# Moving one layer-norm step of an attention pipeline from VectorE to GpSimd, and its consumers behind other work

## Chip, cores and metric

The kernel runs on one core of a Trainium2 chip, in float32. The metric is the device time of the whole program in microseconds (us). It was run three times.

## What is computed

Two layers, one after the other, on x of shape (128 sequences, 64 steps, 256 features). The change touches the first only, a linear attention block with a FiLM output:

```python
xn = layernorm(x) * norm_scale + norm_bias
q, k, v = xn @ Wq + bq, xn @ Wk + bk, xn @ Wv + bv      # 16 heads of 16
k = where(mask, -inf, k); v = where(mask, 0, v)
q = softmax(q, axis=-1)            # over the 16 features of a head
k = softmax(k, axis=2)             # over the 64 steps
attn = einsum('bhse,bhsd->bhed', k, v)
y = einsum('bhtd,bhed->bhte', q, attn)
h = layernorm(y) * (1 + scale) + shift     # scale, shift: from the conditioning
x = x + silu(h) @ film_out_W + film_out_b
```

The second layer (a state-space scan over the 64 steps, with its own layer norm, projections, gate and residual) reads this x and follows when the first is over.

## The kernel before

The kernel is one program with a separate instruction list for each engine: TensorE (PE), VectorE (DVE), ScalarE (ACT), GpSimd (POOL) and SyncE (SP, which issues the loads and stores). An engine runs its list strictly in the order written; between engines there are only counting semaphores. Three helpers write the waits: `later(engine, s, k)` waits until step `s` has been done for tile `k`; `reuse(engine, s, k, slots)` waits until the buffer that tile `k` is to use, one of `slots`, has been released by step `s`; `apart` adds an instruction that only keeps two waits apart.

The first layer works on 64 tiles of 128 rows (two sequences each). It is a software pipeline of eight stages, written out by `attention_iterations`: there are 71 iterations j, and in iteration j stage s works on tile j - s. So all stages are present for j from 7 to 63. The stages that matter here:

- stage 0: statistics of the row (`row_stats`, then `row_meanvar` into `mv`), both on DVE.
- stage 1: POOL turns the variance into `rstd` (two small instructions, L1046 and L1048, for all three layer norms of the iteration at once). DVE forms `xn = (x - mean) * rstd` (L1358). PE transposes `xn` in two blocks (L1150) into the PSUM bank `b_xT`. ACT copies it out with scale and bias as `xnT` (L1207), which has two slots.
- stage 2: PE multiplies `xnT` by the key weights (L1132) and by the query and value weights (L1142). DVE adds key bias and mask (L1346), takes the maximum of k (L1368), adds the bias of q and v (L1379), subtracts the maximum of k (L1382, here called kk), takes the maximum of q (L1385) and subtracts it (L1394, `qe`). ACT takes the exponentials of k (L1214) and of q (L1223) and copies the masked v to `vt` (L1226).
- stage 3: sums and reciprocals on DVE (L1332 to L1340), k normalised on POOL (L1056), k and q transposed on PE (L1168, L1171), copied by ACT as `kq` (L1219).
- stage 4: the product of v and k on PE in two halves (L1115), masked on DVE as `attnT` (L1363); y on PE (L1158), scaled on DVE as `yt` (L1389), its statistics on DVE.
- stage 5: `yn` on POOL (L1036), transposed on PE (L1187), FiLM and a tanh on ACT (L1235 `fu`, L1239 `fth`).
- stage 6: `fs` on DVE (L1374), the output projection on PE (L1179), `x1` on DVE (L1401) and its statistics (L1312, L1319).
- stage 7: `xh`, the layer norm of `x1`, on POOL (L1036), then stored.

`yn` has one buffer and `yt` one: DVE's `yt` for tile k waits until POOL has read the one of tile k - 1 (`reuse(ve, S["y_norm"], k4, 1)`), which POOL does in the same iteration.

The order within an iteration is the order written for each engine. PE: first half of the stage-4 product, key product, second half, query and value product, transposes of `xn`, y, transposes of k and q, output projection, transposes of `yn`. ACT: `xnT`, exponential of k, `kq`, exponential of q, `vt`, `fu`, `fth`. POOL: `rstd`, k normalised, `yn`, `xh`, the mask (`mneg`, L1072), bias added to x (`xt`, L1078). DVE: L1332, L1335, L1337, L1340, L1346, statistics of x, `xn`, `attnT`, L1368, mean and variance of x, `fs`, L1379, L1382, L1385, `yt`, `qe`, `x1`, statistics of y and `x1`, their means and variances.

The second layer starts on each engine when all rows of the first have been stored (`attention_over`).

Of the kernel before, what the change touches and what calls it, by code (L numbers as in the profile page):

```python
# [19 lines left out]
ALU = mybir.AluOpType  # L20
ACT = mybir.ActivationFunctionType
# [4 lines left out]
P = 128  # L26
# [4 lines left out]
FB = D // P  # L31
# [19 lines left out]
XRING = 10  # L51
# [6 lines left out]
def build(nc, x, cond, itok, mask, norm_scale, norm_bias, Wq, bq, Wk, bk, Wv, bv,  # L58
# [10 lines left out]
    with ExitStack() as ctx:  # L69
# [7 lines left out]
        ident = sb("ident", [P, P])  # L77
# [12 lines left out]
        ns_col, nb_col, bk_col, fns_col, fnb_col = (col[:, 12 + 2 * i:14 + 2 * i] for i in range(5))  # L90
# [7 lines left out]
        xt = sb("xt", [P, XRING, D], attn_mem)  # L98
# [26 lines left out]
        mv = sb("mv", [P, 3, 2, 2], attn_mem)  # L125
# [82 lines left out]
        def apart(eng):  # L208


            eng.sem_inc(s_apart, 1)

        def later(eng, s, tile, need=1):

            eng.wait_ge(s, tile + need)

        def reuse(eng, s, tile, slots):

            if tile >= slots:
                eng.wait_ge(s, tile + (1 - slots))  # L220
# [796 lines left out]
        @block.gpsimd  # L1017
        def _(gp):
            gp.memset(ident[:, :], 0.0).then_inc(s_pool, 1)
            gp.memset(head_mask[:, :, :], 1.0).then_inc(s_pool, 1)  # L1020
            gp.memset(half_pow[:, :], -0.5).then_inc(s_pool, 1)
            gp.memset(ones_row[:, :], 1.0).then_inc(s_pool, 1)
            gp.wait_ge(s_pool, 4)
            gp.affine_select(out=ident[:, :], in_=ident[:, :], compare_op=ALU.not_equal, fill=1.0, base=0,
                             pattern=[[-1, P]], channel_multiplier=1).then_inc(s_pool, 1)
            hm = head_mask[:, :, :].rearrange("p a (g c) -> p a g c", c=DH)
            gp.affine_select(out=hm, in_=hm, compare_op=ALU.is_ge, fill=0.0, base=0,
                             pattern=[[0, 4], [-DH, P // DH], [0, DH]], channel_multiplier=1).then_inc(s_pool, 1)
            gp.wait_ge(s_pool, 6)
            gp.affine_select(out=hm, in_=hm, compare_op=ALU.is_ge, fill=0.0, base=DH - 1,  # L1030
                             pattern=[[0, 4], [DH, P // DH], [0, DH]], channel_multiplier=-1).then_inc(s_pool, 1)
            gp.wait_ge(s_pool, 7)

            def normalise(dst, src, norm, slot, done):

                gp.tensor_scalar(dst, src, mv[:, norm, slot, 0:1], rstd[:, norm, slot, 0:1],  # L1036
                                 ALU.subtract, ALU.mult).then_inc(S[done], 1)

            def iteration(j, stages):
                done = [n for n, stage in enumerate((1, 5, 7)) if stage in stages]  # L1040
                if done:
                    p, n = (j - 1) % 2, slice(done[0], done[-1] + 1)
                    for norm in done:
                        later(gp, S[("x_meanvar", "y_meanvar", "x1_meanvar")[norm]], j - (1, 5, 7)[norm])
                    apart(gp)
                    gp.tensor_scalar(rstd[:, n, p, 1:2], mv[:, n, p, 1:2], EPS, None, ALU.add).then_inc(S["var_plus"], 1)  # L1046
                    later(gp, S["var_plus"], j - 1)
                    gp.tensor_tensor(rstd[:, n, p, 0:1], rstd[:, n, p, 1:2],  # L1048
                                     half_pow[:, None, :].to_broadcast([P, len(done), 1]), ALU.pow)\
                        .then_inc(S["rstd_ready"], 1)  # L1050
                    later(gp, S["rstd_ready"], j - 1)
                if 3 in stages:
                    k = j - 3
                    kk = kT[:, k % 2, :, :]
                    later(gp, S["k_rec"], k)
                    gp.tensor_tensor(kk, kk, krec[:, :, None].to_broadcast([P, FB * SEQS, STEPS]), ALU.mult)\  # L1056
                        .then_inc(S["k_normed"], 1)
                if 5 in stages:
                    k = j - 5
                    reuse(gp, S["ynT_ready"], k, 1)  # L1060
                    apart(gp)
                    normalise(yn[:, :], yt[:, :], 1, k % 2, "y_norm")
                if 7 in stages:
                    k = j - 7
                    gp.wait_ge(s_xh_out[k % 2], 16 * (k // 2) + 16)
                    apart(gp)
                    normalise(xh[:, k % 2, :], x1[:, k % 2, :], 2, k % 2, "xh_ready")
                if 0 in stages:
                    gp.wait_ge(s_mk[j % MRING], 16 * (j // MRING) + 16)
                    reuse(gp, S["k_biased"], j, MRING)  # L1070
                    apart(gp)
                    gp.tensor_scalar(mneg[:, j % MRING, :], mask_bc[:, j % MRING, :], 1.0, -1e30,  # L1072
                                     ALU.is_equal, ALU.mult).then_inc(S["mneg_ready"], 1)
                if 2 in stages:
                    k = j - 2
                    x = xt[:, k % XRING, :]
                    later(gp, S["x_norm"], k)
                    gp.tensor_tensor(x, x, b_fo[:, :], ALU.add).then_inc(S["x_biased"], 1)  # L1078

            attention_iterations(gp, iteration)  # L1080
            mamba_gpsimd(gp)


        @block.tensor
        def _(pe):
# [33 lines left out]
            def iteration(j, stages):  # L1119
# [18 lines left out]
                if 2 in stages:  # L1138
# [3 lines left out]
                        mm = pe.matmul(b_qvp[:, :], xnT[:, k % 2, c, :], w_qv[:, c, :],  # L1142
                                       start=(c == 0), stop=(c == FB - 1))
                    mm.then_inc(S["qv_ready"], 1)
                if 1 in stages:
                    k = j - 1
                    later(pe, S["x_norm"], k)
                    reuse(pe, S["xnT_ready"], k, 1)
                    for c in range(FB):
                        mm = pe.transpose(b_xT[:, c * P:(c + 1) * P], xn[:, c * P:(c + 1) * P], ident[:, :])  # L1150
                    mm.then_inc(S["xT_ready"], 1)
                if 4 in stages:
                    k = j - 4
                    later(pe, S["at_masked"], k)
# [19 lines left out]
                if 6 in stages:  # L1174
                    k = j - 6
                    later(pe, S["film_act"], k)
                    reuse(pe, S["x1_ready"], k, 1)
                    for c in range(FB):
                        mm = pe.matmul(b_fo_ps[:, 0:D], fs[:, c, :], w_fo[:, c, :],  # L1179
                                       start=(c == 0), stop=(c == FB - 1))  # L1180
                    mm.then_inc(S["proj_ready"], 1)
                if 5 in stages:
                    k = j - 5
                    later(pe, S["y_norm"], k)
                    reuse(pe, S["film_in"], k, 1)
                    for c in range(FB):
                        mm = pe.transpose(b_ynT[:, c * P:(c + 1) * P], yn[:, c * P:(c + 1) * P], ident[:, :])  # L1187
                    mm.then_inc(S["ynT_ready"], 1)
# [6 lines left out]
        def _(act):  # L1195
# [3 lines left out]
            act.activation(cond_T[:, :, :].rearrange("p a b -> p (a b)"), bank[0][:, :], ACT.Copy).then_inc(s_ae, 1)  # L1199

            def iteration(j, stages):
                if 1 in stages:
                    k = j - 1
                    later(act, S["xT_ready"], k)
                    reuse(act, S["qv_ready"], k, 2)
                    for c in range(FB):
                        ins = act.activation(xnT[:, k % 2, c, :], b_xT[:, c * P:(c + 1) * P], ACT.Identity,  # L1207
                                             scale=ns_col[:, c:c + 1], bias=nb_col[:, c:c + 1])
                    ins.then_inc(S["xnT_ready"], 1)
                if 2 in stages:  # L1210
                    k = j - 2
                    later(act, S["k_shifted"], k)
# [7 lines left out]
                if 2 in stages:  # L1220
                    k = j - 2
                    later(act, S["q_shifted"], k)
                    act.activation(qe[:, k % 2, :], qe[:, k % 2, :], ACT.Exp).then_inc(S["q_exp"], 1)  # L1223
                    later(act, S["qv_biased"], k)
                    reuse(act, S["at_ready"], k, 4)
                    act.activation(vt[:, k % 4, :], qv[:, D:2 * D], ACT.Copy, scale=keep[:, k:k + 1])\  # L1226
                        .then_inc(S["v_ready"], 1)
                if 5 in stages:
                    k = j - 5
                    later(act, S["ynT_ready"], k)  # L1230
# [16 lines left out]
        def _(ve):  # L1247
# [77 lines left out]
            def iteration(j, stages):  # L1325
# [24 lines left out]
                if 0 in stages:  # L1350
                    ve.wait_ge(s_x[j % XRING], 16 * (j // XRING) + 16)
                    row_stats(xt[:, j % XRING, :], 0, j, "x_stats", "x_meanvar")
                if 1 in stages:
                    k1 = j - 1
                    later(ve, S["rstd_ready"], j - 1)
                    reuse(ve, S["xT_ready"], k1, 1)
                    apart(ve)
                    ve.tensor_scalar(xn[:, :], xt[:, k1 % XRING, :], mv[:, 0, k1 % 2, 0:1],  # L1358
                                     rstd[:, 0, k1 % 2, 0:1], ALU.subtract, ALU.mult).then_inc(S["x_norm"], 1)
                if 4 in stages:  # L1360
                    later(ve, S["at_ready"], k4)
                    reuse(ve, S["y_ready"], k4, 1)
# [83 lines left out]
```

## Time and profile before

| | |
|---|---|
| time, median of 3 runs | 2119.37 us (2119.23 to 2119.76) |
| profiled execution, its time | 2119.23 us |
| its span | 2117.5 us |
| busy, share of the span | PE 92%, DVE 90%, ACT 80%, POOL 70% |
| PE weight loads | 72% |

The span is the stretch between the first and the last instruction of the profiled execution; its time is 1.7 us more. The attention pipeline fills the stretch from about 37 to 507 us, the second layer the rest. The busy shares are means over both layers, so what the first layer is bound by is read from its own stretch. L1142 is line 1142 of the kernel.

### The profile page before, as it was taken

Reading aid. Unit: us, or ns where it says so; the run is one execution under the profiler, and the core shown is the slowest. Engines: PE = TensorE matmul, PEld = TensorE weight load, DVE = VectorE, ACT = ScalarE, POOL = GpSimd, SP = SyncE. Lnnn points to the kernel's source line nnn. Section 1 sums busy time; section 2 is a strip of 40 time slices with the busy share of each in tenths; the row PEclk is TensorE's granted clock in tenths of the full one; section 3 lists DMA queues with packets and bytes.
Section 4 is the critical chain, followed back from the end, with each engine's and each line's share of the span. In section 5 each row is a group of like instructions: output and inputs, shape, how many; then the busy total and the mean of one; then the engine's idle time right before and its main releaser. Section 6 shows DMA issues by size and latency. Waiting matters only on the chain. (4 is left out here: it accounts for less than half of the span.)

```text
span 2117.5 us, 43927 instructions
## 1 busy us (share of the span) xinstructions
PE 1944.8 (92%) x13241; PEld 1533.2 (72%) x13241; DVE 1903.4 (90%) x3692; ACT 1688.2 (80%) x3586; POOL 1480.2 (70%) x1754
## 2 busy tenths in 40 slices
PE   4999999995799999999999999999999999999860
PEld 2666666663478878787878878787887878787760
DVE  3999999994799999999999999999999999999973
ACT  1565565653899999999999999999999999999740
POOL 2688888886368678696968768696877869685420
PEclk9999999997999999999999999999999999999995
DMA  5122222211000000000000000000000000000408
GB/s 157 46 69 64 70 67 66 70 54 60 1 11 11 11 11 16 7 17 16 11 11 11 11 11 16 17 11 11 11 11 11 16 7 21 1 11 2 169 25 303
DMA packets 71548, 80.84 MB, mean 38 GB/s; under 512 B 12243, under 2 KB 63635, under 8 KB 69268
## 3 DMA queue, kind: packets, MB, share of 16 engines
q1 hardware_dynamic: 66132, 69.65, 10.3%
q10 hardware_dynamic: 5184, 8.39, 1.1%
q8 instruction: 110, 1.80, 0.4%
q14 instruction: 122, 1.00, 0.2%
HBM read 44.46 MB, written 33.55 MB: 37 GB/s over the span
## 5 line engine op out<-in xcount | busy, mean ns | idle before, releaser
L693 ACT ACTIVATE decay<-dtT,decay_rate 128x256 f32<-128x256 f32 x2048 | 863.7, 495 | 0.4
L574 PE MATMUL bank<-ident,decay 128*128 128x128 f32 x4096 | 617.7, 273 | 45.6 <-DVE state L827 20.7
L584 PEld LDWEIGHTS bank<-ident,scaled 128*128 128x128 f32 x4096 | 490.1, 142 | 213.3 <-issue 180.0
L584 PE MATMUL bank<-ident,scaled 128*128 128x128 f32 x4096 | 618.0, 274 | 0.2 <-POOL scaled L493 0.2
L574 PEld LDWEIGHTS bank<-ident,decay 128*128 128x128 f32 x4096 | 476.5, 141 | 61.7 <-ACT decay L693 51.6
L493 POOL TENSOR_SCALAR scaled<-state,bc 128x512 f32<-128x512 f32 x384 | 264.6, 697 | 209.8 <-DVE state L827 178.7
L493 POOL TENSOR_SCALAR scaled<-fresh,bc 128x512 f32<-128x512 f32 x384 | 265.3, 697 | 180.9 <-DVE fresh L827 122.7
L817 DVE TENSOR_TENSOR bank<-bank,fresh 128x512 f32<-128x512 f32 x512 | 340.0, 691 | 46.2 <-PE bank L574 42.5
L817 DVE TENSOR_TENSOR bank<-bank,state 128x512 f32<-128x512 f32 x512 | 343.6, 692 | 33.7 <-PE bank L574 30.4
L827 DVE SCALAR_TENSOR_TENSOR fresh<-dtx,bc,bank 128x512 f32<-128x512 f32 x512 | 357.1, 738 | 0.0
L827 DVE SCALAR_TENSOR_TENSOR state<-dtx,bc,bank 128x512 f32<-128x512 f32 x512 | 357.1, 738 | 0.0
L511 POOL TENSOR_TENSOR xs<-xs,tap 128x512 f32<-128x512 f32 x174 | 223.0, 1282 | 13.3
L1207 ACT ACTIVATE xnT<-bank,col 128x128 f32<-128x128 f32 x128 | 51.7, 454 | 159.5 <-PE bank L1150 159.5
L507 POOL TENSOR_SCALAR tap<-raw,taps 128x512 f32<-128x512 f32 x174 | 121.7, 699 | 24.3 <-DVE xs L919 23.9
L1142 PE MATMUL bank<-w_qv,xnT 128*128 128x512 f32 x256 | 128.2, 624 | 0.0
L614 PE MATMUL bank<-w_out,zs 128*128 128x256 f32 x512 | 126.3, 380 | 1.4 <-DVE zs L836 0.9
L626 PE MATMUL bank<-hT,w_in 128*128 128x512 f32 x240 | 122.3, 595 | 1.8 <-ACT hT L704 1.3
L617 PE MATMUL bank<-hT,w_in 128*128 128x512 f32 x240 | 122.9, 594 | 0.0
L739 ACT ACTIVATE scaled<-state,bc 128x512 f32<-128x512 f32 x128 | 91.0, 711 | 26.5 <-DVE state L827 26.5
L739 ACT ACTIVATE scaled<-fresh,bc 128x512 f32<-128x512 f32 x128 | 90.9, 710 | 12.9 <-DVE fresh L827 12.5
L1115 PE MATMUL bank<-kq,vt 64*128 64x128 f32 x512 | 90.8, 297 | 9.0 <-ACT kq L1219 3.1
L614 PEld LDWEIGHTS bank<-w_out,zs 128*128 128x128 f32 x512 | 89.9, 190 | 10.2 <-issue 1.1
(158 smaller groups left out, 3178.3 us busy)
## 6 DMA issues: line engine op xcount, KB each, us to landing
xt<-in_x_dram SPq DMA_DIRECT2D x64, 128.0 KB, 2.3
resid<-x SPq DMA_DIRECT2D x64, 128.0 KB, 1.7
normed<-xh SPq DMA_DIRECT2D x64, 128.0 KB, 1.7
ssm_out<-yo SPq DMA_DIRECT2D x32, 256.0 KB, 2.1
fin_r<-resid SPq DMA_DIRECT2D x8, 1024.0 KB, 12.5
xg<-normed SPq DMA_DIRECT2D x60, 128.0 KB, 2.1
mask_bc<-in_mask_BxS_ik_dram SPq DMA_DIRECT2D x64, 64.0 KB, 2.9
fin_y<-ssm_out SPq DMA_DIRECT2D x32, 128.0 KB, 2.9
```

The source lines that it names most:

```text
L493: gp.tensor_scalar(dst, h, cn, 1.0, ALU.mult, ALU.mult).then_inc(s_scaled_p, 1)
L511: gp.tensor_tensor(x, x, tap[:, :], ALU.add).then_inc(s_tapadd, 1)
L574: mm = pe.transpose(dec_bank[i % DECAY_BANKS][:, m * P:(m + 1) * P], decay[:, i // BLOCK % 2, n % GROUP, m, t % HALF * P:(t % HALF + 1) * ...
L584: mm = pe.matmul(y_bank[t % HALF][:, m * P:(m + 1) * P], scaled[:, i % RING, m * P:(m + 1) * P], ident[:, :], is_transpose=True, start=Fal ...
L614: mm = pe.matmul(side[:, q * D:(q + 1) * D], zs[k % 2][:, m, t * P:(t + 1) * P], w_out[:, m, :], start=(m == 0), stop=(m == CB - 1))
L617: mm = pe.matmul(side[:, :], w_in[:, piece, DI + b * P:DI + (b + 1) * P], hidden(k)[:, piece, :], start=(piece == 0), stop=(piece == FB - 1))
L626: mm = pe.matmul(side[:, :], w_in[:, piece, b * P:(b + 1) * P], hidden(k)[:, piece, :], start=(piece == 0), stop=(piece == FB - 1))
L693: act.activation(decay[:, block % 2, e // CB, m, :], dtT[c % 2][:, m, half * HTOK:(half + 1) * HTOK], ACT.Exp, scale=decay_rate[:, m, n:n ...
L739: act.activation(dst, h, ACT.Copy, scale=cn).then_inc(s_scaled_a, 1)
L817: ve.tensor_tensor(dec_bank[i % DECAY_BANKS][:, :], dec_bank[i % DECAY_BANKS][:, :], h, ALU.mult)\
L827: ve.scalar_tensor_tensor(state_of(n, t), dtx[c % 2][:, t, :], bc[:, c % 2, t, n:n + 1], dec_bank[i % DECAY_BANKS][:, :], ALU.mult, ALU.ad ...
L1142: mm = pe.matmul(b_qvp[:, :], xnT[:, k % 2, c, :], w_qv[:, c, :], start=(c == 0), stop=(c == FB - 1))
```

## The change

Three edits, all in the stage 1 of the attention pipeline. The arithmetic stays the same.

1. `xn` is formed by POOL instead of DVE, between the normalising of k and `yn`, through the helper `normalise` that already serves `yn` and `xh`.
2. PE transposes `xn` after the output projection and ahead of the transposes of `yn`, instead of between the query and value product and y.
3. ACT copies `xnT` after `vt` and ahead of `fu`, instead of first in the iteration.

```diff
@@ gpsimd
+                if 1 in stages:
+                    k = j - 1
+                    reuse(gp, S["xT_ready"], k, 1)
+                    apart(gp)
+                    normalise(xn[:, :], xt[:, k % XRING, :], 0, k % 2, "x_norm")
                 if 5 in stages:
                     k = j - 5
                     reuse(gp, S["ynT_ready"], k, 1)
@@ tensor: from behind the query and value product to behind the output projection
-                if 1 in stages:
-                    k = j - 1
-                    later(pe, S["x_norm"], k)
-                    reuse(pe, S["xnT_ready"], k, 1)
-                    for c in range(FB):
-                        mm = pe.transpose(b_xT[:, c * P:(c + 1) * P], xn[:, c * P:(c + 1) * P], ident[:, :])
-                    mm.then_inc(S["xT_ready"], 1)
...
+                if 1 in stages:
+                    k = j - 1
+                    later(pe, S["x_norm"], k)
+                    reuse(pe, S["xnT_ready"], k, 1)
+                    for c in range(FB):
+                        mm = pe.transpose(b_xT[:, c * P:(c + 1) * P], xn[:, c * P:(c + 1) * P], ident[:, :])
+                    mm.then_inc(S["xT_ready"], 1)
@@ scalar: from the head of the iteration to behind vt
-                if 1 in stages:
-                    k = j - 1
-                    later(act, S["xT_ready"], k)
-                    reuse(act, S["qv_ready"], k, 2)
-                    for c in range(FB):
-                        ins = act.activation(xnT[:, k % 2, c, :], b_xT[:, c * P:(c + 1) * P], ACT.Identity,
-                                             scale=ns_col[:, c:c + 1], bias=nb_col[:, c:c + 1])
-                    ins.then_inc(S["xnT_ready"], 1)
...
+                if 1 in stages:
+                    k = j - 1
+                    later(act, S["xT_ready"], k)
+                    reuse(act, S["qv_ready"], k, 2)
+                    for c in range(FB):
+                        ins = act.activation(xnT[:, k % 2, c, :], b_xT[:, c * P:(c + 1) * P], ACT.Identity,
+                                             scale=ns_col[:, c:c + 1], bias=nb_col[:, c:c + 1])
+                    ins.then_inc(S["xnT_ready"], 1)
@@ vector
-                if 1 in stages:
-                    k1 = j - 1
-                    later(ve, S["rstd_ready"], j - 1)
-                    reuse(ve, S["xT_ready"], k1, 1)
-                    apart(ve)
-                    ve.tensor_scalar(xn[:, :], xt[:, k1 % XRING, :], mv[:, 0, k1 % 2, 0:1],
-                                     rstd[:, 0, k1 % 2, 0:1], ALU.subtract, ALU.mult).then_inc(S["x_norm"], 1)
```

`normalise`, which the new lines call, is in the code above.

## Rows read from the trace of the kernel before

**Rows 1.** Windows: stretch, its length, busy us of each engine, granted PE clock, DMA.
```profile
core 0: us, PE busy (x) PEld busy (x) DVE busy (x) ACT busy (x) POOL busy (x), PEclk, DMA share, GB/s
300.00:400.00 100.00, 98.31 (x581) 68.28 (x577) 98.42 (x317) 59.83 (x160) 82.34 (x101) 1.00 0.22 67
...
50.00:55.00 5.00, 2.63 (x19) 2.15 (x19) 3.97 (x13) 2.41 (x6) 2.72 (x6) 1.00 0.27 65
...
485.00:490.00 5.00, 4.69 (x23) 3.53 (x24) 2.56 (x8) 1.46 (x4) 3.21 (x3) 0.66 0.10 31
```

**Rows 2.** Timeline of POOL, iteration 40: start us, length us, instruction, [idle before].
```profile
303.69 0.24 POOL L1046 TENSOR_SCALAR rstd<-mv 128x3 f32<-128x3 f32 x1 [0.92 <-DVE mv L1319]
...
304.97 0.61 POOL L1056 TENSOR_TENSOR kT<-kT,krec 128x256 f32<-128x256 f32 x1
305.58 1.26 POOL L1036 TENSOR_SCALAR yn<-yt,mv,rstd 128x256 f32<-128x256 f32 x1
306.83 1.32 POOL L1036 TENSOR_SCALAR xh<-x,mv,rstd 128x256 f32<-128x256 f32 x1
...
310.62 0.24 POOL L1046 TENSOR_SCALAR rstd<-mv 128x3 f32<-128x3 f32 x1 [0.92 <-DVE mv L1319]
```

**Rows 3.** Timeline of DVE, iteration 40.
```profile
304.21 0.61 DVE L1346 SCALAR_TENSOR_TENSOR kT<-bank,col,mneg 128x128 f32<-128x128 f32 x2
...
305.07 0.66 DVE L1358 TENSOR_SCALAR xn<-xt,mv,rstd 128x256 f32<-128x256 f32 x1
305.66 0.68 DVE L1363 TENSOR_TENSOR attnT<-bank,head_mask 128x512 f32<-128x512 f32 x1
...
306.98 0.68 DVE L1379 TENSOR_TENSOR qv<-bank,b_qv 128x512 f32<-128x512 f32 x1
307.58 0.41 DVE L1382 TENSOR_TENSOR kT<-kT,kmax 128x256 f32<-128x256 f32 x1
...
308.24 0.41 DVE L1389 TENSOR_TENSOR yt<-bank,qrec 128x256 f32<-128x256 f32 x1
308.57 0.41 DVE L1394 TENSOR_TENSOR qe<-qv,qmax 128x256 f32<-128x256 f32 x1
```

**Rows 4.** Timeline of PE, iteration 40.
```profile
302.68 1.16 PE L1132 MATMUL bank<-xnT,w_k 128*128 128x128 f32 x8
...
304.40 1.98 PE L1142 MATMUL bank<-w_qv,xnT 128*128 128x512 f32 x4
...
306.23 0.38 PE L1150 MATMUL bank<-ident,xn 128*128 128x128 f32 x2
306.54 0.66 PE L1158 MATMUL bank<-attnT,kq 128*64 128x128 f32 x8
```

**Rows 5.** Timeline of ACT, end of iteration 39 and head of iteration 40.
```profile
302.08 0.42 ACT L1223 ACTIVATE qe<-qe 128x256 f32<-128x256 f32 x1
...
302.80 1.27 ACT L1235 ACTIVATE fu<-bank,film_t,film_s 128x64 f32<-128x64 f32 x4
...
306.64 0.81 ACT L1207 ACTIVATE xnT<-bank,col 128x128 f32<-128x128 f32 x2 [2.13 <-PE bank L1150]
```

**Rows 6.** Timeline of the pipeline's filling, iterations 2 to 4.
```profile
46.03 0.69 DVE L1379 TENSOR_TENSOR qv<-bank,b_qv 128x512 f32<-128x512 f32 x1 [1.39 <-PE bank L1142]
46.25 0.81 ACT L1207 ACTIVATE xnT<-bank,col 128x128 f32<-128x128 f32 x2 [5.45 <-PE bank L1150]
...
47.11 1.16 PE L1132 MATMUL bank<-xnT,w_k 128*128 128x128 f32 x8 [0.90 <-ACT xnT L1207]
...
53.88 1.16 PE L1132 MATMUL bank<-xnT,w_k 128*128 128x128 f32 x8
...
57.63 0.69 DVE L1379 TENSOR_TENSOR qv<-bank,b_qv 128x512 f32<-128x512 f32 x1 [0.28 <-PE bank L1142]
```

**Rows 7.** Timeline of PE, the last key product (iteration 65).
```profile
476.18 1.16 PE L1132 MATMUL bank<-xnT,w_k 128*128 128x128 f32 x8
```

**Rows 8.** Timeline of POOL and DVE, iteration 65.
```profile
481.36 0.73 POOL L1078 TENSOR_TENSOR xt<-xt,b_fo 128x256 f32<-128x256 f32 x1
...
481.58 0.79 DVE L1394 TENSOR_TENSOR qe<-qv,qmax 128x256 f32<-128x256 f32 x1
```

## The prediction

> **What bounds the kernel now.** I read the windows first. In the attention pipeline (300 to 400 us) DVE is busy 98.42 of 100 us and PE 98.31, POOL 82.34, ACT 59.83 [rows 1]. Two engines look like the bound, so I went on to the timeline of one iteration, engine by engine. The reader is to see in it where an engine waits. One iteration is 310.62 - 303.69 = 6.93 us [rows 2]. DVE's instructions follow each other without a gap: DVE sets the period. PE has little to spare. POOL waits 0.92 us in each iteration for DVE's last mean and variance [rows 2], so its own work is 6.93 - 0.92 = 6.01 us. ACT waits 2.13 us for the transposes of `xn` [rows 5]. Only this pipeline is touched. The second layer starts after it, so I take what the pipeline gains or loses as the whole difference.
>
> **What is removed.** `xn` leaves DVE: from its start at 305.07 to the next start at 305.66 is 0.59 us [rows 3]. DVE's own work falls to 6.93 - 0.59 = 6.34 us per iteration.
>
> **What is added to POOL.** No row has `xn` on POOL, but two rows are the same helper with the same shape: `yn` 305.58 to 306.83, that is 1.25, and `xh` 1.32 us [rows 2]. I take 1.25 (the start to start time); from below, the `kT` row of the same 128x256 took 0.61, from above 1.32. POOL's work becomes 6.01 + 1.25 = 7.26 us, already more than 6.93: the 0.92 us of cover is gone and 0.33 sticks out. That is the first new bound.
>
> The Trainium skill (GPSIMD Engine Reference, section 4.1 Engine selection) says that for elementwise work a one-input operation on GpSimd is "roughly line-rate". By that rule xn would cost POOL about what it cost DVE, and POOL would stay below 6.93. The rows of `yn` and `xh` don't agree; I go by them.
>
> **What is moved: PE and ACT.** The transposes (306.23 to 306.54, 0.31 us [rows 4]) cost the same in their new place. POOL's `xn` ends 1.89 + 1.25 = 3.14 us after `rstd` (1.89 is 305.58 - 303.69 [rows 2]), PE gets to the transposes later than that, so this wait is covered. The move on ACT is not. Before, `xnT` was ready at 306.64 + 0.81 = 307.45, while PE's next key product comes one period after 302.68, at 309.61 [rows 4, 5]: more than 2 us of cover. Now ACT does it only after the exponential of q and `vt`, and both of these need the q and v of the same iteration, which need the key product ahead of them on PE. So a ring closes, once around per iteration. Its length, from the start of the key product:
> - PE: key product, half of stage 4, q and v product, and the handover to DVE's L1379: 57.63 - 53.88 = 3.75 us. This row did wait for PE [rows 6]. In steady state 304.40 + 1.98 - 302.68 = 3.70 plus a handover agrees [rows 4].
> - DVE: from L1379 to `qe`, 308.57 - 306.98 = 1.59 [rows 3], through kk, the maximum of q and `yt`; then to ACT's exponential 0.44 (302.08 plus a period is 309.01) [rows 5]. Together 2.03. `yt` is inside this stretch and adds POOL's `yn` as a condition: it ends about 1.89 + 1.25 + 1.25 = 4.39 after `rstd`, ahead of `yt` at 5.01 (3.75 + 308.24 - 306.98), with `rstd` near 0. It fits.
> - ACT: exponential to the end of `vt` 302.80 - 302.08 = 0.72, `xnT` 0.81 [rows 5], handover to PE 47.11 - 47.06 = 0.05 [rows 6]. Together 1.58.
>
> The ring is 3.75 + 2.03 + 1.58 = 7.36 us. It is 0.10 longer than POOL's 7.26, so it sets the period, and PE waits for `xnT` where it waited for nothing. Does POOL add to it? `rstd` comes 310.62 - 308.24 = 2.38 after `yt` starts [rows 2, 3], so 7.39 after the key product; the next ring starts at 7.36. POOL runs alongside with about 0.1 to spare. DVE then idles 7.36 - 6.34 = 1.02 us per iteration, in two places: ahead of the key bias L1346 and ahead of L1379. Queued behind those waits are `attnT` and kk, both with slack as PE's y and POOL's `yn` show above.
>
> `fu` and `fth` move behind `xnT`, 0.81 later on ACT; `fs` reads them in the next iteration, just ahead of L1379, about 3 us into the ring, while they end about 1.7 us into it (1.27 [rows 5], and for `fth` the 0.42 of the exponential of the same shape, after `xnT`): hidden. DVE's own order from L1346 (1.16 + 0.04 after the key product starts) to L1379 takes 306.98 - 304.21 - 0.59 = 2.18, so L1379 could start at 3.38, ahead of the 3.75 at which PE's result comes [rows 3, 4]. The loads and stores of SP hang on `x1` and `xh` alone and keep their places.
>
> **The filling.** Before the ring repeats, the first trips are late too. `xn` of tile 0 costs 1.25 instead of 0.59: + 0.66. DVE's L1379 of iteration 2 was at 46.03 [rows 6]; with 0.66, then 1.26 (1.59 without `yt`, one spacing of 0.33), 0.44 and 1.58, the key product of iteration 3 starts at 49.97 instead of 47.11. Without the half of stage 4 PE needs 1.16 + 1.98 + 0.04 = 3.18, DVE and ACT 1.70 + 1.58, and `kq` stands in ACT's way by perhaps 0.15 (an estimate): iteration 4's starts at 56.6 instead of 53.88. That is 2.7 us.
>
> **The sum.** From iteration 4 to 65 there are 61 periods. Before: 476.18 - 53.88 = 422.30 us [rows 6, 7], 6.92 each. After: 61 x 7.36 = 449.0, and the last key product starts at 56.6 + 449.0 = 505.6, which is 29.4 later. What follows it has no `xn` and is as before; DVE's first step then has a shorter backlog, which I count as nothing since its L1379 waits for the same product. So 2119.23 (the profiled run's own time; the median is 0.14 more) + 29.4 = 2148.6, and 2149 in round numbers.
>
> **Rivals.**
> - POOL is the only bound: the ring is shorter than I make it, because the ends of matmuls are modelled. The period is 7.26, floor of what POOL's rows allow: 56.6 + 442.9 - 476.18 = 23.3, so 2142.5. For it speaks that 0.10 is all that separates the two; against it, that every link of the ring is from a row.
> - Ring and POOL disturb each other: POOL's three normalisings now overlap `fs`, kk and `qe`. DVE's `qe` took 0.79 instead of 0.41 when POOL's `xt` had started 0.22 ahead [rows 8]. If one such wait of 0.2 falls into the ring, or the three take 1.35 each, the period is about 7.56: + 41.6, 2161. Against it: kk at 307.58 ran in 0.41 wholly inside `xh` (306.83 to 308.15) [rows 2, 3].
> - DVE's two-input steps wait for the whole of POOL's normalising. In the new order kk (4.35) meets the end of `yn` (about 4.4), and `qe` (5.34) falls into `xh` (until about 5.74): 0.07 + 0.40 more in the ring, 7.83, so + 58 and 2177. The kk row above speaks against it. The Trainium skill (SBUF — State Buffer, section SBUF: two separate sides) has this as a rule: whichever of the two starts first holds the shared pair "for the whole instruction". The trace agrees for `xt` in kind, and not for `xh`.
> - PE's clock falls, since PE now idles about 0.6 us per iteration. Where it was busy 4.69 of 5 us after a pause in the drain it was granted 0.66; but with 2.63 of 5 us in the filling it kept 1.00 [rows 1], and it would be busy 9 tenths now. At 1.2 instead of 2.4 GHz the 3.70 us of PE in the ring would double: some 225 us more.
> - Faster: POOL's `xn` costs no more than the `kT` row, 0.61. The point from which this decides is the 0.92 us that POOL has to spare. DVE's 0.59 would then be free, and PE at 98.31 of 100 would bound at 6.93 x 0.983 = 6.81, 0.11 less in each of 61: 7 us, 2112. The ring as summed stands against this by itself: it would have to be 0.44 us shorter.
> - The relief and the delay cancel, within 4 us of before: the ring would have to end between 6.86 and 6.99. Nothing in the rows gives that.
>
> **How the numbers follow.** Ring at 7.36, within a tenth: 0.60. POOL alone, 7.26: 0.14. Disturbed, up to 7.6: 0.15. Full waits of DVE: 0.05. Clock: 0.01. Faster 0.02, no change 0.03. The predicted time is that of the ring, 2149. The range goes from 2140 (POOL alone with 2 us less of filling) to 2161 (one disturbance in each ring) and leaves out the last four. A measurement of this kernel can tell about 0.2%, 4 us, from no change: slower 0.95, same 0.03, faster 0.02.
>
> **What would show it.** In the profile after, the iteration should be 7.3 to 7.4 us (start of `rstd` to the next). POOL's wait at L1046 should shrink from 0.92 to about 0.1, its L1036 should have 3 times 1.25 to 1.35. PE's key product L1132 should wait for ACT's `xnT`, DVE's L1379 for PE's L1142, and `xnT` for nothing but ACT's own order. DVE should be busy about 86 of 100 us and PE about 92. If L1046 has no wait and L1132 none either, POOL alone is the bound. If L1382 or L1394 take over 0.45, it is the disturbance. The prediction is wrong if the period stays below 7.2: then `xn` on POOL is cheaper than `yn` and the ring has slack that I didn't see.

## The result, and the profile after

| | before | after |
|---|---|---|
| median | 2119.57 us (4 runs, 2119.23 to 2124.66) | 2156.42 us (4 runs, 2156.19 to 2158.41) |
| ratio, 95% interval | | 1.017 (1.0156 to 1.0182) |
| profiled execution: time, span | 2119.23, 2117.5 us | 2158.14, 2156.4 us |
| busy, share of span: PE, DVE, ACT, POOL | 92, 90, 80, 70% | 91, 87, 78, 72% |

The change makes the kernel 36.9 us slower; the forecast was 29.6 slower, range 2140 to 2161. One kernel's own runs lie up to some 5 us apart (before: 2119.0 to 2126.0 over all its runs); a likely source is taken up in the experiments.

The windows of the kernel after, in the columns of [rows 1]:

```profile
core 0: us, PE busy (x) PEld busy (x) DVE busy (x) ACT busy (x) POOL busy (x), PEclk, DMA share, GB/s
47.00:49.50 2.50, 0.85 (x4) 0.31 (x2) 1.77 (x4) 0.42 (x1) 0.13 (x1) 0.99 1.05 356
...
52.00:54.50 2.50, 2.50 (x8) 1.62 (x8) 1.31 (x5) 0.00 (x0) 2.29 (x3) 0.50 0.04 11
...
50.00:60.00 10.00, 7.27 (x22) 4.67 (x22) 5.01 (x17) 3.32 (x9) 4.02 (x6) 0.66 0.30 63
60.00:70.00 10.00, 8.98 (x34) 5.23 (x34) 5.52 (x17) 2.32 (x6) 3.90 (x6) 0.66 0.03 7
...
300.00:400.00 100.00, 92.64 (x543) 63.55 (x542) 88.36 (x287) 55.41 (x153) 93.79 (x111) 1.00 0.22 66
```

From 300 to 400 us no engine is busy all the time any more. DVE fell from 98.42 to 88.36, PE from 98.31 to 92.64, POOL rose from 82.34 to 93.79 [rows 1]. No engine's own work is then plainly the bound; what sets the period is a ring, a closed chain of steps in which each waits for the one before it, once around per iteration. The timeline of one iteration shows it (start us, length us, instruction, [idle before <-releaser]; other instructions left out):

```profile
301.79 1.16 PE L1137 MATMUL bank<-xnT,w_k 128*128 128x128 f32 x8 [0.52 <-ACT xnT L1230]
301.96 0.24 POOL L1046 TENSOR_SCALAR rstd<-mv 128x3 f32<-128x3 f32 x1
...
303.85 1.23 POOL L1036 TENSOR_SCALAR xn<-xt,mv,rstd 128x256 f32<-128x256 f32 x1
...
305.54 0.69 DVE L1377 TENSOR_TENSOR qv<-bank,b_qv 128x512 f32<-128x512 f32 x1 [0.30 <-PE bank L1147]
...
307.14 0.42 DVE L1392 TENSOR_TENSOR qe<-qv,qmax 128x256 f32<-128x256 f32 x1
...
307.58 0.42 ACT L1220 ACTIVATE qe<-qe 128x256 f32<-128x256 f32 x1
...
308.31 0.79 ACT L1230 ACTIVATE xnT<-bank,col 128x128 f32<-128x128 f32 x2
308.48 0.72 POOL L1083 TENSOR_TENSOR xt<-xt,b_fo 128x256 f32<-128x256 f32 x1
...
309.15 1.16 PE L1137 MATMUL bank<-xnT,w_k 128*128 128x128 f32 x8 [0.53 <-ACT xnT L1230]
...
309.32 0.24 POOL L1046 TENSOR_SCALAR rstd<-mv 128x3 f32<-128x3 f32 x1
```

From key product to key product it is 309.15 - 301.79 = 7.36 us. The links are 3.75 (to DVE's L1377), 1.60 (to `qe`), 0.44, 0.73 (exponential and `vt`) and 0.84 (`xnT` and handover). PE waits 0.5 for `xnT` and DVE 0.3 for PE; before, DVE ran without a gap [rows 3]. POOL has 309.32 - (308.48 + 0.72) = 0.12 us between `xt` and the next `rstd`, where [rows 2] has 0.92. Not all of that is to spare: in `act_early` below, where POOL is itself the bound, 0.09 us stay there. So POOL's own sum is about 7.33 and only some 0.03 us are free. The two bounds of the forecast are both there, the ring just ahead.

Where are the 38.9 us between the two profiled executions? The last key product starts at 515.18 instead of 476.18 [rows 7], 39.0 later: all of it is in the attention pipeline, ahead of that product. Iteration 12's starts at 108.29 before and 125.19 after, 16.9 later; from there the 53 periods are 7.358 us each (before 6.941), 22.1 later. The forecast for iteration 12 was 56.6 + 8 x 7.36 = 115.5. The steady part came out as forecast, 390.0 against 390.1 us. The filling took 9.7 us more than forecast. Its key products and some of its q and v products:

```profile
51.08 2.08 PE L1137 MATMUL bank<-xnT,w_k 128*128 128x128 f32 x8 [3.22 <-ACT xnT L1230]
...
52.95 3.62 PE L1147 MATMUL bank<-w_qv,xnT 128*128 128x512 f32 x4
...
60.01 1.47 PE L1137 MATMUL bank<-xnT,w_k 128*128 128x128 f32 x8 [0.69 <-ACT xnT L1230]
...
62.56 3.78 PE L1147 MATMUL bank<-w_qv,xnT 128*128 128x512 f32 x4
...
77.83 2.07 PE L1137 MATMUL bank<-xnT,w_k 128*128 128x128 f32 x8 [0.89 <-ACT xnT L1230]
```

The same products take 1.16 and 1.98 us in [rows 4, 6]. The granted clock was 0.66 from 50 to 70 us, a mean of stretches at 0.50 and at 1.00 (1.2 and 2.4 GHz): it read 0.99 from 47 to 49.5 us and, behind the wait of 3.22 us, 0.50 from 52 to 54.5. Before, the windows of 50 to 70 us read 1.00:

```profile
50.00:60.00 10.00, 6.94 (x42) 4.76 (x43) 8.59 (x26) 4.48 (x11) 4.47 (x8) 1.00 0.16 39
60.00:70.00 10.00, 9.37 (x55) 6.38 (x54) 8.99 (x28) 4.62 (x13) 6.90 (x10) 1.00 0.00 1
```

### The profile page after: what moved, and what is told of

Same layout as the page of the kernel before. It is cut to its first block and busy times, and to the rows that moved or that the text cites. A ratio compares the mean times of both kernels' runs of the same rounds, so it can differ in the third digit from the quotient of the medians.

```text
span 2156.4 us, 43927 instructions
## 1 busy us (share of the span) xinstructions
PE 1954.7 (91%) x13241; PEld 1534.6 (71%) x13241; DVE 1882.2 (87%) x3628; ACT 1681.2 (78%) x3586; POOL 1558.1 (72%) x1818
## 5 line engine op out<-in xcount | busy, mean ns | idle before, releaser
L1211 ACT ACTIVATE kT<-kT 128x256 f32<-128x256 f32 x64 | 26.6, 416 | 222.7 <-DVE kT L1380 222.7
L1147 PE MATMUL bank<-w_qv,xnT 128*128 128x512 f32 x256 | 133.4, 645 | 0.0
L1137 PE MATMUL bank<-xnT,w_k 128*128 128x128 f32 x512 | 77.2, 296 | 37.5 <-ACT xnT L1230 37.5
L1137 PEld LDWEIGHTS bank<-xnT,w_k 128*128 128x128 f32 x512 | 64.6, 198 | 50.0 <-ACT xnT L1230 50.0
```

Source lines behind the costliest of these rows:

```text
L1137: mm = pe.matmul(b_kT[:, m * P:(m + 1) * P], w_k[:, c, m * P:(m + 1) * P], xnT[:, k % 2, c, :], start=(c == 0), stop=(c == FB - 1))
```

## The experiments

Two theories stood against each other. The ring theory: the period is the ring PE, DVE, ACT, closed by the new place of `xnT`. The POOL theory: the loss is that `xn` is slower on POOL. Later the clock in the filling was added. Ratios are to runs of the kernel before on the same chip. Its median was 2120.06 or 2120.07 us on two chips and 2122.25 on the one of `order_xt`, `warm2` and `act_xn_y`, so a difference of medians between experiments can be off by some 2 us. "Period" is the mean from iteration 12 to 65, from the starts of the key products.

### Order alone

`xn` stays on DVE; PE and ACT have the new order.

```diff
-                if 1 in stages:      # gpsimd: xn
-                    ...
+                if 1 in stages:      # vector: xn as before
+                    ...
```

> Only the order of the change: PE transposes xn behind the output projection and ACT copies xnT behind vt, but DVE still forms xn. Ring theory (the period is key product -> L1379 -> qe -> exponential -> vt -> xnT -> key product, 7.36 us): POOL has nothing to do with it, so the period stays 7.36 us although POOL works only 6.01 us per iteration, and the time is within 5 us of the changed kernel, about 2150 to 2158 us. POOL theory (the slower xn on POOL is the whole loss): the period is DVE's 6.93 us again and the time is 2119 to 2124 us.

Measured: median 2175.08 us, 1.0218 (1.0164 to 1.0272), period 7.786. Both theories missed. The POOL theory falls: with POOL idle 1.92 us per iteration and DVE doing `xn`, the loss is larger than in the full change. The ring theory had the place right and the size wrong: it expected 7.36 and 2150 to 2158 us. The timeline:

```profile
307.19 1.16 PE L1132 MATMUL bank<-xnT,w_k 128*128 128x128 f32 x8 [0.96 <-ACT xnT L1225]
...
307.23 0.24 POOL L1046 TENSOR_SCALAR rstd<-mv 128x3 f32<-128x3 f32 x1 [1.92 <-DVE mv L1319]
...
308.39 0.61 DVE L1346 SCALAR_TENSOR_TENSOR kT<-bank,col,mneg 128x128 f32<-128x128 f32 x2 [0.56 <-PE bank L1132]
...
311.08 0.68 DVE L1379 TENSOR_TENSOR qv<-bank,b_qv 128x512 f32<-128x512 f32 x1
...
311.69 0.52 DVE L1382 TENSOR_TENSOR kT<-kT,kmax 128x256 f32<-128x256 f32 x1
...
312.37 0.73 POOL L1078 TENSOR_TENSOR xt<-xt,b_fo 128x256 f32<-128x256 f32 x1
...
312.79 0.59 DVE L1394 TENSOR_TENSOR qe<-qv,qmax 128x256 f32<-128x256 f32 x1
...
313.42 0.42 ACT L1215 ACTIVATE qe<-qe 128x256 f32<-128x256 f32 x1 [0.28 <-DVE qe L1394]
...
314.98 1.16 PE L1132 MATMUL bank<-xnT,w_k 128*128 128x128 f32 x8 [0.95 <-ACT xnT L1225]
```

The ring is now 311.08 - 307.19 = 3.89 (no wait for PE: DVE's own order, with `xn` in it, is longer than PE's way), 1.71 to `qe`, 0.63, 1.56: 7.79. Against 7.36 that is 0.14 for `xn` in DVE's way and 0.11 and 0.19 for kk (0.52) and `qe` (0.59), which meet POOL's `mneg` and `xt`. So given the new order, `xn` on POOL is worth 0.43 us per iteration. One of the four runs took 2154.05 us, 20 less than the others. It has no profile. Its granted clock, 0.973, was the lowest of the four, so a better clock is not the reason; which one is, is open.

### `xt` moved on POOL

Order alone, and POOL's addition to `xt` behind the normalising of k.

```diff
                 if 5 in stages:      # gpsimd: in front of yn
+                (the five lines of stage 2, moved up)
```

> As order_only (period 7.79 us where the ring as forecast is 7.36), with POOL's two-input addition to xt moved from the end of its iteration to behind the normalising of k, where it meets neither kk nor qe on DVE. Contention theory: of the 0.43 us, 0.29 are kk (0.52 instead of 0.41) and qe (0.59 instead of 0.41) waiting for POOL's mneg and xt, the rest is DVE's xn in the way from L1346 to L1379. So qe takes 0.41 again and the period falls to 7.5 to 7.65 us, the time by 8 to 18 us, 2157 to 2167 us. If the durations do not depend on what POOL does at the time, 2173 to 2177 us as before.

Measured: 2167.16 us, 1.0205 (1.0188 to 1.0222), period 7.610. The period is inside the expected span, the time at its upper edge (2167).

```profile
305.67 0.73 POOL L1062 TENSOR_TENSOR xt<-xt,b_fo 128x256 f32<-128x256 f32 x1
305.82 0.72 DVE L1358 TENSOR_SCALAR xn<-xt,mv,rstd 128x256 f32<-128x256 f32 x1
...
308.39 0.41 DVE L1382 TENSOR_TENSOR kT<-kT,kmax 128x256 f32<-128x256 f32 x1
...
309.38 0.41 DVE L1394 TENSOR_TENSOR qe<-qv,qmax 128x256 f32<-128x256 f32 x1
```

kk and `qe` take 0.41 again, and `xn`, which now meets `xt`, takes 0.72 instead of the 0.57 of order alone. The period gives back 0.18, as the contention theory has it; a part of the wait went to another instruction in the ring. The Trainium skill (SBUF — State Buffer, section SBUF: two separate sides) says that when a VectorE instruction with two inputs in SBUF meets one of GpSimd that reads SBUF, the one that starts first has the shared pair of ports for its whole instruction. The traces agree that kk and `qe` stretch when such an instruction of POOL runs, but not on the length: in order alone `qe`, begun 0.42 into `xt` with 0.31 of it left, lost only 0.18.

### `xn` on POOL alone

PE and ACT keep the order of before.

```diff
-                if 1 in stages:      # vector: xn
-                    ...
+                if 1 in stages:      # gpsimd: xn, between the normalising of k and yn
+                    ...
```

> Only the move of xn to POOL; PE and ACT keep the order of before. Ring theory: the ring through vt and xnT is not there. POOL alone would bound at 7.25 us; but PE now waits for POOL's xn ahead of y, and the way rstd -> xn (3.19) -> transposes, y, k and q transposes (1.39) -> projection (1.07) -> x1 to the last mean and variance and back to rstd (1.74) sums to 7.39 us. So a period of 7.25 to 7.4, POOL waiting for DVE's mv by at most 0.15, PE's L1150 waiting for xn, and 2140 to 2150 us. POOL theory: the whole loss is here as well, the same time as the changed kernel, 2154 to 2158 us.

Measured: 2149.92 us, 1.0133 (1.0115 to 1.0151), period 7.434. The time is as the ring theory expected. The period is 0.04 us above the ring that it had summed (7.39) and 0.03 above its span, and POOL waits 0.35 for `rstd`'s input where at most 0.15 was expected: POOL's three normalisings took 1.22 to 1.23 each, so its own sum is shorter here. The ring is another one: POOL's `xn`, PE's transposes, the projection, `x1`, `rstd`. Its waits are in the timeline:

```profile
303.42 0.44 PE L1155 MATMUL bank<-ident,xn 128*128 128x128 f32 x2 [0.45 <-POOL xn L1036]
...
305.94 0.42 DVE L1399 TENSOR_TENSOR x<-bank,xt 128x256 f32<-128x256 f32 x1 [0.51 <-PE bank L1184]
...
307.67 0.24 POOL L1046 TENSOR_SCALAR rstd<-mv 128x3 f32<-128x3 f32 x1 [0.35 <-DVE mv L1324]
```

So the edits don't add up. From 6.94, the order alone costs 0.85 and POOL's `xn` alone 0.49 per iteration; both together 0.42.

### One more copy in the ring

```diff
                 if 1 in stages:      # scalar, between vt and xnT
                     k = j - 1
+                    act.activation(cond_s[:, 0:D], cond_t[:, 0:D], ACT.Copy)
                     later(act, S["xT_ready"], k)
```

> The changed kernel with one more copy (128x256, about 0.33 us from start to start) on ACT between vt and xnT; nothing reads its result. ACT is busy only 55 of 100 us. Ring theory: the copy is in the ring and each of the 61 periods grows by all of it, 7.36 to about 7.69 us, so 20 us and more in the filling, 2176 to 2180 us. If the bound is POOL and the ring has slack, ACT's copy costs nothing, 2156 to 2159 us.

Measured: 2174.63 us, 1.0255 (1.024 to 1.0271), period 7.664. The median is 1.4 us below the expected span, the period 0.03 below the expected one.

```profile
305.61 0.40 ACT L1227 ACTIVATE cond_s<-cond_t 128x256 f32<-128x256 f32 x1
305.91 0.79 ACT L1231 ACTIVATE xnT<-bank,col 128x128 f32<-128x128 f32 x2
...
306.75 1.16 PE L1137 MATMUL bank<-xnT,w_k 128*128 128x128 f32 x8 [0.83 <-ACT xnT L1231]
```

The copy takes 305.91 - 305.61 = 0.30 us of an engine that is busy 56 of 100, and the period grows by 7.664 - 7.358 = 0.306: all of it, so the ring had no slack. POOL is again close behind: its `yn` took 1.50 us and `xh` 1.41 in this order, and 0.13 us are left ahead of `rstd`. What keeps POOL apart from the ring is order alone, where POOL idles 1.92 us.

### `xnT` ahead of the exponential of q

```diff
+                if 1 in stages:      # scalar: xnT behind kq instead of behind vt
+                    ...
                 if 2 in stages:
                     k = j - 2
                     later(act, S["q_shifted"], k)
```

> The changed kernel with one undoing: ACT copies xnT behind kq, ahead of the exponential of q and vt. Ring theory: that ring loses 0.72 us and is no bound any more (about 6.8 us); POOL, whose starts add up to 7.24 us without a pause, is the next bound, so the period is 7.24 to 7.27 and 61 periods save 6 to 7 us in the steady part, 2145 to 2150 us; PE's key product waits for nothing. If POOL and the ring are one bound (POOL theory) nothing changes, 2154 to 2158 us.

Measured: 2149.71 us, 1.0132 (1.0115 to 1.0149), period 7.403 by the mean, 7.42 between two `rstd`. The time is in the expected span, the steady part is not: the period did not fall to 7.24 but rose by 0.05. PE waits for nothing at the key product, so this ring is gone; POOL runs without a pause, but its `xn` takes longer:

```profile
302.65 1.50 POOL L1036 TENSOR_SCALAR xn<-xt,mv,rstd 128x256 f32<-128x256 f32 x1
...
302.82 0.39 DVE L1372 SCALAR_TENSOR_TENSOR fs<-fth,fu 128x256 f32<-128x256 f32 x1
...
305.46 0.42 DVE L1387 TENSOR_TENSOR yt<-bank,qrec 128x256 f32<-128x256 f32 x1 [0.98 <-POOL yn L1036]
...
307.38 0.72 POOL L1083 TENSOR_TENSOR xt<-xt,b_fo 128x256 f32<-128x256 f32 x1
...
308.19 0.24 POOL L1046 TENSOR_SCALAR rstd<-mv 128x3 f32<-128x3 f32 x1
```

With DVE's `fs` 0.17 us behind its start `xn` needs 1.50 instead of 1.23, `yn` and `xh` need a little less (1.21 and 1.22 instead of 1.26 and 1.33), and POOL's sum is 7.42. Although POOL is full, 308.19 - (307.38 + 0.72) = 0.09 us stand ahead of `rstd`. The expectation of 7.24 had counted the whole gap of 0.12 as free; with 0.09 of it POOL's sum in the changed kernel is 7.33. So without the ring the change would still be slower: POOL alone is 0.39 us per iteration above the 6.94 of before. The 6.7 us by which the median is below the changed kernel's come from the filling (key product of iteration 12 at 113.89 instead of 125.19).

### The filling

The filling is the stretch until all stages are present. Three kernels test it. In the first two PE transposes the identity where it would idle; nothing reads the results.

```diff
                 if 2 in stages:      # tensor, warm_fill
                     k = j - 2
-                    later(pe, S["xnT_ready"], k)
                     reuse(pe, S["k_biased"], k, 1)
+                    for _ in range({2: 4, 3: 14}.get(j, 4) if j <= 9 else 0):
+                        pe.transpose(b_kT[:, 0:P], ident[:, :], ident[:, :])
+                    later(pe, S["xnT_ready"], k)
...
+                    for _ in range(24 if j == 1 else 0):      # ahead of the first transposes of xn
+                        pe.transpose(b_xT[:, 0:P], ident[:, :], ident[:, :])
```

> The changed kernel with transposes of the identity added on PE where it idles in the filling: 24 ahead of the first transposes of xn, 4, 14 and then 4 per iteration ahead of the key product up to iteration 9; their results are overwritten and nothing of the output changes. Clock theory (some 11 us of the loss are the filling, where PE's granted clock is at half until 88 us instead of 45 us, because each pass of the ring leaves PE idle): with PE kept busy the clock rises earlier and 4 to 9 us come back, 2147 to 2152 us. If the filling is long for the waits alone, nothing comes back or the extra work adds to it, 2156 to 2160 us.

Measured: 2153.24 us, 1.0153 (1.0134 to 1.0172), 1 us above the expected span. Iteration 12 at 117.12 instead of 125.19; period 7.420 instead of 7.358, because the key product now starts 0.14 us behind the end of `xnT` instead of 0.05. The clock was 1.00 up to 70 us, but 0.66 again from 70 to 80. The second kernel has the changed kernel's own waits from iteration 10 on, and more transposes, 20 in iteration 3 and 8 in iteration 6:

> As warm_fill (which was 3.2 us faster than the changed kernel although its steady period was 7.42 instead of 7.36 us, since PE's key product there started 0.14 instead of 0.05 us behind xnT), but from iteration 10 on with the changed kernel's own waits, and more transposes in iterations 3 and 6. Clock theory: the 8 us that warm_fill had ahead at iteration 12 stay, and the 3 us lost to the period come back, so 2147 to 2151 us with a steady period of 7.36. If the gain was chance in the filling, 2153 to 2158 us.

Measured: 2147.80 us, 1.0125 (1.0108 to 1.0142), period 7.358, iteration 12 at 114.46. Its windows:

```profile
50.00:60.00 10.00, 8.26 (x47) 5.07 (x45) 7.16 (x23) 2.85 (x8) 5.57 (x9) 1.00 0.37 70
60.00:70.00 10.00, 8.39 (x53) 5.93 (x54) 7.63 (x25) 4.48 (x13) 6.21 (x9) 1.00 0.01 2
```

The clock is 1.00 where it was 0.66, PE has more to do, and the kernel is 8.6 us faster than the changed one. Iteration 12 is 1.0 us ahead of the forecast's 115.5. The Trainium skill (TensorE: Matmul & The Clock Gate, Part 1: The HAM clock gate) says that the clock follows how busy PE is. The traces agree in that the clock was 0.50 behind PE's long wait and stayed at 1.00 in `warm2`, where the waits were filled.

The third kernel has the way of before up to iteration 7 and all three edits from 8 on.

```diff
-                if 1 in stages:
+                if 1 in stages and j > 7:      # in the new places; j <= 7 in the old ones
```

> The changed kernel with the way of before in the filling: for iterations up to 7 xn is on DVE and PE and ACT have the old order; from iteration 8 on all three edits are in. If the mis-sized term of the prediction is the filling (5 us later at iteration 4, and 6 more until the period has settled), these are gone: what is left is 57 periods by 0.43 us, 24 us, and perhaps 1 or 2 us for the switch, so 2143 to 2147 us. If the loss above the forecast came from elsewhere (the drain, the second layer), the time is still 2152 to 2158 us.

Measured: 2148.94 us, 1.0131 (1.0116 to 1.0147), period 7.359. 2 us above the expected span, and its runs are in two groups, 2146.39 and 2146.87, 2151.02 and 2151.18. The profiled one is of the slower group, and it had a stretch at half clock in the filling (0.50 from 54.5 to 57 us) though its order there is that of before:

```profile
48.41 1.16 PE L1137 MATMUL bank<-xnT,w_k 128*128 128x128 f32 x8 [0.90 <-ACT xnT L1219]
...
55.48 2.07 PE L1137 MATMUL bank<-xnT,w_k 128*128 128x128 f32 x8
...
64.54 1.16 PE L1137 MATMUL bank<-xnT,w_k 128*128 128x128 f32 x8
```

9.06 us for an iteration that took 60.32 - 53.88 = 6.44 before. PE's waits just ahead were 0.80 and 1.37 us; in the kernel before they were 1.00 and 1.37, and the clock stayed at 1.00. So whether the clock falls in the filling is in part chance. The kernel before probably owes its slower runs to the same: the 16 of its 31 runs beside the experiments that took 2119.0 to 2120.3 us had a mean granted clock of 0.977, the 15 that took 2121.1 to 2126.0 one of 0.972 to 0.975. None of the slower ones was profiled, so where in the span their clock fell is not shown.

### `xn` on ACT: faster than both

```diff
+                if 1 in stages:      # gpsimd, behind rstd
+                    k = j - 1
+                    reuse(gp, S["x_norm"], k, 2)
+                    apart(gp)
+                    gp.tensor_scalar(nmr[:, k % 2:k % 2 + 1], mv[:, 0, k % 2, 0:1], rstd[:, 0, k % 2, 0:1], -1.0,
+                                     ALU.mult, ALU.mult).then_inc(S["x_nmr"], 1)
...
+                    later(act, S["x_nmr"], k)      # scalar, head of the iteration
+                    reuse(act, S["xT_ready"], k, 1)
+                    act.activation(xn[:, :], xt[:, k % XRING, :], ACT.Identity, scale=rstd[:, 0, k % 2, 0:1],
+                                   bias=nmr[:, k % 2:k % 2 + 1]).then_inc(S["x_norm"], 1)
```

> The kernel before with xn formed by ACT instead of DVE (scale rstd, bias -mean*rstd, which POOL works out in one more 128x1 instruction), at the head of ACT's iteration; PE and ACT keep the order of before. DVE loses the 0.59 us as in the change, POOL gains about 0.3 instead of 1.25 us, ACT 0.4 of its idle time, and the ring through vt and xnT is not there. DVE's work is 6.34 us, PE's without its waits for kq about 6.65; so PE is the bound, the period falls from 6.93 to 6.65 to 6.8 us and the time to 2102 to 2112 us. If relief of DVE is worth nothing because PE was already the bound, 2118 to 2121 us.

Measured: 2110.39 us, 0.9953 (0.9939 to 0.9966), period 6.774.

```profile
298.76 0.25 POOL L1047 TENSOR_SCALAR rstd<-mv 128x3 f32<-128x3 f32 x1 [0.20 <-issue]
...
300.52 0.60 ACT L1213 ACTIVATE xn<-xt,nmr,rstd 128x256 f32<-128x256 f32 x1 [1.26 <-POOL nmr L1057]
...
301.17 0.30 PEld L1157 LDWEIGHTS bank<-ident,xn 128*128 128x128 f32 x2 [0.50 <-ACT xn L1213]
...
305.53 0.25 POOL L1047 TENSOR_SCALAR rstd<-mv 128x3 f32<-128x3 f32 x1 [0.21 <-issue]
```

DVE gets the same relief as in the change, and here it is worth 9.7 us. PE's matmuls are busy 99.89 of the 100 us of the window. PE's loads wait 0.5 us for ACT's `xn`, so I tried to take the transposes out of the way, behind y:

```diff
                 if 4 in stages:      # tensor: y
                     ...
+                if 1 in stages:      # transposes of xn, moved from in front of y
+                    ...
```

> As act_xn (2110.4 us, period 6.77 us, where PE still waits 0.5 us per iteration for ACT's xn ahead of its transposes), with PE's transposes of xn behind y. Theory: the period of act_xn is a ring rstd -> nmr -> xn -> transposes -> y -> projection -> x1 -> rstd; taking the transposes behind y gives it 0.3 to 0.6 us of slack and leaves PE's own work, 6.6 to 6.7 us, as the bound: 4 to 9 us less, 2101 to 2107 us. If PE's own work is 6.77 us already, no change, 2110 us.

Measured: 2127.25 us, 1.0024 (1.0015 to 1.0033), period 7.000. A miss, and the same mistake as the change under study on a smaller scale:

```profile
304.55 0.81 ACT L1220 ACTIVATE xnT<-bank,col 128x128 f32<-128x128 f32 x2 [1.62 <-PE bank L1167]
...
305.56 0.59 ACT L1232 ACTIVATE kq<-bank 128x512 f32<-128x512 f32 x1
...
306.20 0.71 PE L1122 MATMUL bank<-kq,vt 64*128 64x128 f32 x4 [0.17 <-ACT kq L1232]
```

ACT's list has `xnT` ahead of `kq`. Coming later, `xnT` holds back `kq`, and PE's first product of the next iteration waits for that. The ring runs through the moved transposes again.

## Why the prediction was right, and where it was off

The direction was right, the ring was the bound at the length forecast, and the time lies in the range; the filling was mis-sized. That the time lies in the range is in part luck: the range reached up to 2161 for a disturbance in the ring, which did not come, and the 9.7 us lost in the filling used that room.

- What bounds before: DVE, with PE close. `act_xn` bears it out: 0.59 us less on DVE and the period falls by 0.17. What bounds at 6.77 is open: PE's matmuls count as busy all the time, yet its loads wait 0.50 for `xn`, and `act_xn_y`, which was to tell, closed another ring.
- `xn` on POOL at 1.25: 1.23 (303.85). POOL's sum of 7.26 came to 7.33: the forecast had counted all of the 0.92 us ahead of `rstd` as idle, and 0.09 of such a gap stay when POOL is full.
- The ring of 7.36: measured 7.36, link by link (3.75, 2.04, 1.57 against 3.75, 2.03, 1.58), and the extra copy shows that it binds. POOL's 0.1 to spare was 0.03.
- The filling at 2.7 us by iteration 4 is the step that failed. Iteration 4's key product came at 60.01, 6.1 us later than before where 2.7 were forecast, so 3.4 over, and 6.3 more were lost against the forecast by iteration 12: 9.7 in all. 0.95 us of this is the setup, which ended later in this execution (`xn`'s first `rstd` at 38.47 instead of 37.52) and does not belong to the change. The rest goes with PE's clock at half: from 51.08 to 60.01 an iteration took 8.93 us where the forecast had 6.6, and two later ones took 10.1 and 10.6 (60.01 to 70.15, 77.83 to 88.40) where it had 7.36. `warm2` gave it all back and more, 10.7 us at iteration 12, since its clock was also 1.00 up to 47 us, where even the kernel before had a stretch at 0.50. I had taken the durations of PE in the filling from rows of the kernel before at a clock of 1.00.
- The rival that PE's clock falls was written for the steady state, with 0.01. There it did not happen: 92.64 of 100 us busy kept 1.00. It happened in the filling, where one wait was 3.22 us, and cost some 9 us, not 225 (an estimate: 9.7 less 0.95). It should have been a term of the filling.
- "DVE's two-input steps wait for POOL" was no part of the change's own period: kk took 0.41 and `qe` 0.42. It decides in its neighbours: 0.3 of order alone. In `act_early` it is POOL's `xn` that waits, beside DVE's `fs`.
- "Faster", "no change" and "POOL alone" did not come. What separates the last from the result is some 0.03 us per iteration, and when the ring was opened POOL's own sum grew from 7.33 to 7.42. That bound is not a constant: it depends on which of DVE's instructions fall beside it.

What the forecast did not see is how the edits share the loss. It called POOL's 0.33 the first new bound and the ring the second. The runs show that the order is the costly edit (0.85 alone), and that `xn` on POOL pays half of it back in that order: 0.14 us since it takes `xn` out of DVE's way in the ring, and 0.30 since kk and `qe` no longer meet POOL's `mneg` and `xt`. The change is slower because `xnT` was put behind work that needs the q and v of the same iteration; undoing that alone is no cure, as POOL's own work then bounds at 7.42.

## What to carry to other kernels

In a software pipeline in which each engine has a fixed order, moving a step later on one engine can close a ring, when something now ahead of it there depends on what the step feeds: write down the ring from the step's consumer back to the step, once around per iteration, and compare its length with the busiest engine's sum. Relief of the busiest engine is worth something only if the work goes to an engine with idle time, in a place where it joins no ring that is longer than the period. When two bounds lie as close as the ring and POOL here, removing one gives nothing. And take the filling of a pipeline as a stage of its own, with PE's durations at either clock.

## What the runs showed of the hardware

- PE's granted clock in the filling fell from 0.99 (47 to 49.5 us) to 0.50 (52 to 54.5 us) with a wait of 3.22 us between them, and was 1.00 from 40 to 100 us in `warm2`, where the waits were filled with transposes. At 0.50 the q and v product took 3.62 to 3.78 us instead of 1.98. The runs of the kernel before fall into two groups, 2119.0 to 2120.3 us at a mean granted clock of 0.977 and 2121.1 to 2126.0 us at 0.972 to 0.975.
- POOL's normalising of 128x256 took 1.22 to 1.23 us undisturbed, 1.26 to 1.33 in the kernels before and after with DVE's `xn`, `fs` or kk at its start, and 1.50 with `fs` starting 0.17 behind it in `act_early` (0.09 behind in the run with one more copy), while `fs` itself kept its 0.39.
- With two waits ahead of one matmul, writing the one that comes last in second place moved its start from 0.05 to 0.14 us behind the end of the producer, 0.06 us in each period (`warm_fill`, in iterations where no transposes were added; `warm2`, with the old order of waits there, had the old period).
- The same normalisation on ACT (scale and bias from two columns) took 0.60 us, less than half of POOL's time and about DVE's 0.66.
